# A decoder of two layers on one core: no clearing of weight rows, and sixteen small products moved

### What does this kernel compute?

```python
x = _layernorm(x + _L0_attn_ref(x, ...))            # causal, 16 heads, biases
x = _layernorm(x + _L0_xattn_ref(x, ctx_512, ctx_512))
x = _layernorm(x + _L0_ffn_ref(x, gate_w, W, atoms, expert_atom_weights, importance, mask_idx))
x = _layernorm(x + _L1_attn_ref(x, ...))            # causal, 32 heads, rotary
x = _layernorm(x + _L1_xattn_ref(x, ctx_512, ...))
x = _layernorm(x + _L1_ffn_ref(x, ...))             # 32 experts, 6 of them for each row
```

```python
deltas = softmax(expert_atom_weights) @ atoms        # (8, 64) @ (64, 2048)
weighted = deltas * sigmoid(importance)
out = xt @ W.T + contrib.T                           # contrib: entries placed by mask_idx, 2 experts of 8 for each row
```

```python
d = silu(xs @ w_gate[e]) * (xs @ w_up[e]) @ w_down[e]   # (rows, 256) -> 176 -> 256
```

### Which lines change?

The clearing of T.wd's rows, both parts, is taken out, with the semaphores that announce it and the waits for them on SP and POOL. So that rows 88 to 127 are never read, the down products of both stages, and DVE's copy to G.wd, run over rows 0 to 87 (MH); the clearing of G.hT and ACT's wait for it go too.

The sixteen atom products are issued one at a time: number 2m in `transpose_att(m)`, behind its waits and ahead of the transposes, number 2m+1 in `project_out(m)`, behind its wait and ahead of the projection, for units m = 0 to 7. The first `transpose_att` waits for v at 4 and not 7. PE's transpose of the atom weights moves from (-1, 1) to (0, 0), DVE's copy of it from (0, 0) to (0, 1), the work on the importance to (3, 0), the casts of the indices to (4, 0), and `entry_values` from (1, 0) to (8, 3), where it waits for seventeen steps of eaw_on_pe and no longer two. The core of the diff:

```diff
             T.later_count = 16 * len(later)
-            sp.wait_ge(T.low_cleared, 1)
             sp.wait_ge(placed, ST * 16)
...
                 else:
-                    pe.wait_ge(v, 7)
+                    pe.wait_ge(v, 4)
+                expert_atoms(2 * m)
                 for j in range(KT):
                     last = pe.transpose(M[:, j * 128:(j + 1) * 128], T.att[:, j * 128:(j + 1) * 128], T.ident[:])
...
                 pe.wait_ge(at_copied, nth(m, with_out))
+                expert_atoms(2 * m + 1)
...
-            def expert_atoms():
-                pe.wait_ge(v, 4)
-                for t in range(ST):
-                    last = pe.matmul(M[:, 384 + t * E0:384 + (t + 1) * E0], F.atoms[:, t * 128:(t + 1) * 128], F.eawT[:],
-                                     start=True, stop=True)
-                last.then_inc(eaw_on_pe, 1)
+            def expert_atoms(t):
+
+                if t < ST:
+                    pe.matmul(M[:, 384 + t * E0:384 + (t + 1) * E0], F.atoms[:, t * 128:(t + 1) * 128], F.eawT[:],
+                              start=True, stop=True).then_inc(eaw_on_pe, 1)
...
-                if (w, c) == (-1, 1):
+                if (w, c) == (0, 0):
                     transpose_atoms()
-                if (w, c) == (0, 1):
-                    expert_atoms()
...
-                dve.wait_ge(eaw_on_pe, 2)
+                dve.wait_ge(eaw_on_pe, 1 + ST)
...
-                if (w, c) == (0, 0):
+                if (w, c) == (0, 1):
                     atom_columns()
-                if (w, c) == (1, 0):
+                if (w, c) == (3, 0):
+                    entry_gates()
+                if (w, c) == (4, 0):
+                    places()
+                if (w, c) == (B, 3):
                     entry_values()
...
-            pool.memset(T.wd[64:128, UNITS - LOW:, :, :].rearrange("p u j n -> p (u j n)"), 0.0).then_inc(T.low_cleared, 1)
-            pool.wait_ge(T.low_cleared, 1)
...
-            pool.memset(T.wd[64:128, 0:UNITS - LOW, :, :].rearrange("p u j n -> p (u j n)"), 0.0).then_inc(T.high_cleared, 1)
-            pool.wait_ge(T.high_cleared, 1)
...
-            sp.wait_ge(T.high_cleared, 1)
             T.high_count = load_units(a, T, range(LOW, UNITS), sp, T.high_loaded)
...
-                    last = pe.matmul(share[t % 2][:, 0:D], G.hT[v % 2][:, j * 128:(j + 1) * 128], T.wd[:, UNITS - 1 - v % 2, j, :],
+                    last = pe.matmul(share[t % 2][:, 0:D], G.hT[v % 2][0:MH, j * 128:(j + 1) * 128], T.wd[0:MH, UNITS - 1 - v % 2, j, :],
...
-                    if v == 0:
-                        act.wait_ge(padded, 2)
...
-            for par in range(2):
-                dve.memset(G.hT[par][64:128, :], 0.0).then_inc(padded, 1)
...
-                        for rows, w in ((slice(0, SROWS), lower), (slice(SROWS, 128), G.wd[n % 2][:, j, :])):
-                            last = pe.matmul(down_bank[n % 2][rows, 0:D], G.hT[n % 2][:, j * 128:(j + 1) * 128][:, rows], w,
+                        for rows, w in ((slice(0, SROWS), lower), (slice(SROWS, 128), G.wd[n % 2][0:MH, j, :])):
+                            last = pe.matmul(down_bank[n % 2][rows, 0:D], G.hT[n % 2][0:MH, j * 128:(j + 1) * 128][:, rows], w,
```

More of the change, by code:

```diff
@@ L1000, in atom_weights, with places @@
                 dve.tensor_reduce(F.eawmax[:], F.eaw[:], AX.X, ALU.max, negate=True).then_inc(v, 1)
+            def places():
                 dve.tensor_copy(F.col_f[:], F.idx_col[:]).then_inc(columns_ready, 1)
@@ L1012, in atom_columns, with entry_gates @@
                 dve.tensor_copy(F.eawT[:], M[0:ATOMS, 384:384 + E0]).then_inc(v, 1)
+            def entry_gates():
                 dve.wait_ge(eaw_done, 2)
@@ L1241, in route @@
         step = sem("step")
-        padded = sem("padded")
         chosen_ready = sem("chosen_ready")
@@ L1627, in step @@
                     for j in range(2):
-                        lower = T.wd[:, bass.ds(unit[n] * -1 + (UNITS - 1), 1), j, :].rearrange("p a n -> p (a n)")
-                        for rows, w in ((slice(0, SROWS), lower), (slice(SROWS, 128), G.wd[n % 2][:, j, :])):
-                            last = pe.matmul(down_bank[n % 2][rows, 0:D], G.hT[n % 2][:, j * 128:(j + 1) * 128][:, rows], w,
+                        lower = T.wd[0:MH, bass.ds(unit[n] * -1 + (UNITS - 1), 1), j, :].rearrange("p a n -> p (a n)")
+                        for rows, w in ((slice(0, SROWS), lower), (slice(SROWS, 128), G.wd[n % 2][0:MH, j, :])):
+                            last = pe.matmul(down_bank[n % 2][rows, 0:D], G.hT[n % 2][0:MH, j * 128:(j + 1) * 128][:, rows], w,
                                              start=(j == 0), stop=(j == 1), skip_group_check=True)
@@ L1684, in step @@
                     unit = dve.value_load(G.unit[0:1, SHARE * n + 1:SHARE * n + 2], min_val=0, max_val=UNITS - 1)
-                    dve.tensor_copy(G.wd[n % 2][:], T.wd[:, bass.ds(unit * -1 + (UNITS - 1), 1), :, :].rearrange("p a k n -> p (a k) n")).then_inc(wd_ready, 1)
+                    dve.tensor_copy(G.wd[n % 2][0:MH, :, :].rearrange("p k n -> p (k n)"), T.wd[0:MH, bass.ds(unit * -1 + (UNITS - 1), 1), :, :].rearrange("p a k n -> p (a k n)")).then_inc(wd_ready, 1)
             dve.wait_ge(T.low_loaded, T.low_count)
@@ L1950, in decoder @@
         T.arrays = a
-        T.passed, T.later_loaded, T.low_loaded, T.low_cleared, T.high_loaded, T.high_cleared = (
-            ctx.enter_context(nc.semaphore(n)) for n in ("passed", "later_loaded", "low_loaded", "low_cleared", "high_loaded", "high_cleared"))
+        T.passed, T.later_loaded, T.low_loaded, T.high_loaded = (
+            ctx.enter_context(nc.semaphore(n)) for n in ("passed", "later_loaded", "low_loaded", "high_loaded"))
         attention(nc, (ATTN0, CROSS0, ATTN1, CROSS1), T, F)
```

### What did one profiled run look like?

How to read it: one execution, slowest core, us unless ns; L and a number is a source line. 1 busy time by engine, 2 the same in 40 slices (tenths; PEclk the granted TensorE clock), 3 DMA queues, 4 the chain that set the end, 5 groups by cost and what they waited for, 6 DMA issues and landing times. The chain is left out here.

```text
span 823.2 us, 17923 instructions
## 1 busy us (share of the span) xinstructions
PE 732.6 (89%) x6749; PEld 439.9 (53%) x6749; DVE 461.2 (56%) x1185; ACT 314.9 (38%) x732; POOL 216.8 (26%) x265
## 2 busy tenths in 40 slices
PE   3899987876789999999999998699599999999965
PEld 2687764654334454565656776477344444444434
DVE  5546665966548887565645553279433433333326
ACT  0123333444420102444444443233365555555540
POOL 7000011123300000000000000334456666666512
PEclk9789999999869999999999999689899999999989
DMA  8400000000098000000000000194122222222247
GB/s 272 137 2 2 2 2 2 3 2 3 6 311 260 3 1 0 2 2 2 2 2 2 2 3 2 52 279 144 45 72 84 91 84 89 87 86 88 73 143 246
DMA packets 47544, 55.24 MB, mean 67 GB/s; under 512 B 6918, under 2 KB 42598, under 8 KB 46758
## 3 DMA queue, kind: packets, MB, share of 16 engines
q1 hardware_dynamic: 40390, 36.86, 15.0%
q0 software_dynamic: 6656, 16.85, 6.4%
q10 hardware_dynamic: 416, 0.39, 0.2%
HBM read 41.45 MB, written 12.65 MB: 66 GB/s over the span
## 5 line engine op out<-in xcount | busy, mean ns | idle before, releaser
L682 ACT ACTIVATE pt<-bank 128x512 f32<-128x512 f32 x192 | 104.2, 595 | 206.1 <-PE bank L391 113.2
L379 PE MATMUL bank<-kk,qT 32*128 32x256 f32 x768 | 112.5, 410 | 13.3 <-DVE qs L838 10.4
L838 DVE TENSOR_REDUCE qs<-bank 128x4 f32<-128x512 f32 x128 | 82.3, 685 | 55.2 <-PE bank L379 55.2
L1117 POOL TENSOR_TENSOR rstd<-vare,half 128x1 f32<-128x1 f32 x32 | 18.4, 576 | 353.1 <-DVE vare L901 353.0
L1610 PE MATMUL bank<-wgu,g_xgT 128*64 x256 | 90.6, 477 | 0.0
L1610 PE MATMUL bank<-g_wgu,g_xgT 128*64 128x352 f32 x256 | 90.6, 477 | 0.0
L379 PEld LDWEIGHTS bank<-kk,qT 32*128 32x128 f32 x768 | 69.0, 189 | 40.4 <-issue 30.3
L1575 POOL DMA_INDIRECT out_rows<-g_og,g_out_row x64 | 63.4, 990 | 58.1 <-DVE g_og L1679 55.2
L391 PE MATMUL bank<-qT,kk 32*128 32x512 f32 x256 | 75.9, 670 | 1.7 <-ACT pt L682 1.1
L1630 PE MATMUL bank<-wd,g_hT 128*64 x256 | 68.9, 392 | 0.1
L1630 PE MATMUL bank<-g_wd,g_hT 128*64 128x256 f32 x256 | 68.9, 392 | 0.0
(11 more groups left out here) (255 smaller groups left out, 1421.2 us busy)
## 6 DMA issues: line engine op xcount, KB each, us to landing
g_y<-out_rows SPq DMA_DIRECT2D x16, 384.0 KB, 7.9
wgu<-in_L_ffn_w_gate SPq DMA_DIRECT2D x4, 1408.0 KB
wgu<-in_L_ffn_w_up SPq DMA_DIRECT2D x4, 1408.0 KB
wd<-in_L_ffn_w_down SPq DMA_DIRECT2D x32, 176.0 KB
sparse_table<-f_m_re SPq DMA_DIRECT2D x2, 1024.0 KB, 10.9
f_m_re<-sparse_table SPq DMA_DIRECT2D x2, 1024.0 KB, 6.0
f_idx_row<-in_L_ffn_mask_idx SPq DMA_DIRECT2D x1, 1024.0 KB
x_rows<-x_all SPq DMA_DIRECT2D x1, 1024.0 KB, 4.4
```

Source lines behind the costliest of these rows:

```text
L379: return pe.matmul(bank, q, k, start=first, stop=r == 1, skip_group_check=True)
L682: act.activation(T.pt[2 * (t % 2) + u][:, :], STB[u][:, :], ACT.Exp, scale=own[v].scale).then_inc(exp_done, 1)
L838: dve.tensor_reduce(T.qs[v % 3][:, g:g + 2, 32 * j + 16:32 * j + 18], SB[u][:, :].rearrange("p (g e k) -> p g e k", g=2, e=2), AX.X, ALU.m ...
```

### What were the times without the change?

| what | value |
|---|---|
| median of 3 runs | 826.83 us (826.15 to 834.75) |
| the profiled execution | 825.38 us, span 823.2 us |
| PE busy | 732.6 us, 89% of the span |
| DVE, ACT, POOL busy | 461.2, 314.9, 216.8 us |
| mean granted clock of PE | 0.948 |

### What was predicted before the run?

PE was taken as full nearly everywhere, so time is gained where it idles or runs at 1.2 GHz. Gains of 16.1 us less losses of 2.8, net 13.3, took 826.83 to 813.5 us; range 806.5 to 820.5.

### What happened to the run time?

Run time went down by 1.3%.

The changed kernel took 817.07 us in the median of four runs, beside 828.17 us for the kernel before on the same chip: a ratio of 0.987, with a 95% interval of 0.982 to 0.992, so 1.3% faster. The forecast was 813.5 us and a gain of 13.3 us; the time lies within the range given. The profiled execution took 817.53 us (span 815.7) against 825.38 (823.2) before, 7.85 us less. In the profiled execution nearly every local step came out as forecast, and 5.5 us of the gain are missing.

A forecast was written before the change was run, and what follows sets the result against it.

The forecast's parts named there:

- Clearing before the attention removed: First unit's start: DVE's identity cast no longer held up by POOL's clearing, qT at 13.97 instead of 17.57; gain 3.6 us.
- Rival 4: At the start, the removed clearing is not what holds DVE, so both start terms go: 822.1 us, chance 0.05.
- The clock that goes with it: PE from 17.2 to 30.7 us: with its gap shrunk, runs at full clock instead of 0.50; gain 5.0 us.
- rival 1: The start stays slow: PE still at 0.50, or DVE stands before the sparse loads; 818.5 us, chance 0.13.
- Index casts and transpose moved: Around 32.70 us: PE waits less for the normalised atom weights once cast and transpose are moved; gain 0.9 us.
- The sixteen products: First attention, from 44.2 us: removing the atom products' block gains 3.5 us, avoiding the clock fall behind it 3.1 us.
- The way back: First attention's units: the atom products returning one by one, each unit's first mostly hidden by a wait; 2.4 us lost.
- Rival 2: First attention: the scattered atom products pay in full, by changes of tile shape; 820.2 us, chance 0.12.
- entry_values: First cross attention: its seven DVE instructions stick out of DVE's wait for PE in the new place; 0.4 us lost.
- Clearing in the routing: Expert routing: removing POOL's clearing gains nothing on the path, earlier unit loads hardly matter; 0, between -1 and +1 us.
- Down products over 88 rows: Experts' down products: as many matmuls and columns, DVE's copy at the same price; 0 us.
- Rival 3: Experts: the down product's two halves no longer run side by side over 88 rows; 882 us, chance 0.04.

The follow-up runs named there:

- e1: Kernel before with only the clearing (and its waits) taken out and the down products over 88 rows; atom products stay one block: 833.86 us, ratio 0.9915.
- e4: Changed kernel with the routing's clearing and SP's wait for it put back: 827.07 us, ratio 0.984 to the kernel before.
- e10: Changed kernel with 36 early products of zeros on PE and the atom products in idle places of units 5 to 7: 816.55 us, ratio 0.9832.
- e2: Kernel before with only the sparse weights' edits (scattered atom products, moved transposes, casts and entry_values), every clearing in place: 834.95 us, ratio 0.9934.
- e3: Kernel before with only the down products and DVE's copy over 88 rows: 838.25 us, ratio 0.9971.
- e11: Kernel before, all clearings in place, with 36 products of zeros on PE ahead of the first loads: 827.86 us, ratio 0.9987.
- e9: Changed kernel with 36 products of zeros on PE ahead of the first loads: 820.13 us, ratio 0.987 to the kernel before.
- e12: e7's kernel with nine unused transposes of the identity in PE's short waits at the start: 813.61 us, ratio 0.9805 to the kernel before.
- e5: Changed kernel run again unaltered, as reference: 819.77 us, ratio 0.9859 to the kernel before.
- e6: Changed kernel with each of the sixteen atom products issued twice in a row: 820.56 us, ratio 0.9892 to the kernel before.
- e7: Changed kernel with the sixteen atom products moved to units 5 to 7, where PE stands idle: 815.39 us, ratio 0.9814 to the kernel before.

### Why was the prediction right, and where it was not?

*Clearing before the attention removed (3.6).* Right: qT at 13.80, 3.8 us earlier, the cast 0.23 us; e1 has it too. In e4 to e10, whose clock was not yet up at 14 us, qT starts at 14.2 to 14.4, 3.2 to 3.4 us earlier. Rival 4 is out. The Trainium skill, page "SBUF — State Buffer", section "SBUF: two separate sides", says that DVE and GpSimd (POOL) share a pair of ports that an instruction of one of them holds for its whole length while the other waits; the cast that took 7.70 us, ended 0.09 us behind the clearing and takes 0.23 without it agrees.

*The clock that goes with it (5.0).* This is the step that failed, not in size but in kind. I argued that PE's small waits keep the clock up, "as 30.8 to 44.2 did". There it was up already; here it has first to rise, and whether it does differs from execution to execution. With the clearing gone, nine profiles have the short waits of the start as they are (the changed kernel, e1, e4 to e10). In four the second unit's value product comes at 22.6 to 23.6, in one at 27.1, in four at 27.6 to 27.7 with the third at 40.4 to 40.8, no earlier than the 40.15 of the kernel before. Then nothing of the 8.6 us of both start terms is left at that point: rival 1, with a price of 9 us and not 5, in four of nine. I gave it 0.13. With the clearing in place all four profiles (before, e2, e3, e11) have the bad start, without it four of nine have the good one. What decides it stays open: e9 to e11 miss it, and e12 gives a hint. The Trainium skill, page "TensorE: Matmul & The Clock Gate", section "What's actually happening", says that the gate runs free of the kernel's start, so that its moment of change varies, by half a microsecond either way. It varies in these runs too, but by far more: the clock rises at 13 to 14 us in four of the nine profiles and at 39 in four others, and the price is those 25 us at the lower level.

*Index casts and transpose moved (0.9).* 0.8, shown by e1 (9.23 us, unchanged) against e2 (8.42), both with the clock up.

*The sixteen products.* Block and the fall behind it: 6.1 us to the first output transposes, with the first product already in it, against 6.2; e2 has the same 6.1 with the start as before. The way back cost 2.7 from the first to the eighth unit and 0.3 ahead of it, 3.0 against 2.4 (by my own 0.4 us a unit, five units are 2.0 and not 2.2, and the sum 2.2). In e4, e5 and e9, which have the same program there, the way back is 3.9 to 4.1: the clock is low for 6.8 us in it, and for 3.4 in the changed kernel's profile. The mis-sized part is the first product of each unit: I had it mostly hidden by the wait for the copy, but it delays the transposes by 0.32 and the wait gives back only 0.15. Rival 2 is refuted by e6: the shape costs 0.09 us a product, not twice 0.17.

*entry_values (0.4).* +0.4 from the eighth unit to the last, but this stretch is between 382 and 390 us long in the fourteen profiles, so that the agreement says nothing.

*Clearing in the routing (0).* Here 2.5 us were lost, and I had only a general remark for it ("may move by a few us either way"). From the first gate product to the first gate-up product it is 3.6 to 4.2 us in the profiles of before, e2, e4, e6 and e11 and 6.7 in the nine others. e6 has the changed kernel's routing word for word:

```profile
523.47 1.60 PE L518 MATMUL bank<-x_wo,atT 128*128 128x256 f32 x4 [0.47 <-ACT atT L703]
529.67 4.57 PE L1295 MATMUL bank<-packed,x_all 128*128 128x128 f32 x16 [4.60 <-PEq L107]
534.03 3.76 PE L1300 MATMUL bank<-f_gate,g_xT 128*128 128x32 f32 x32
```

So missing clearing doesn't force the lower level. Four of the five with the routing's clearing have the upper one and only one of nine without, which looks like theory B of e4 (the earlier loads have a part in it). But the split shows already ahead of the routing, where the clearing has not begun. The clock falls at the end of the attention, and the last projection (the first line above), 2.08 us long at the lower level and 1.13 at the upper, tells when: it takes 1.55 to 1.60 us in e2, e4, e6 and e11, the four with gate products of 3.8 us, and in the nine with 6.9 us it takes 1.13, 1.8 or 2.07 to 2.08; e3 is among these although it has the clearing. Only the kernel before, with 2.07 and 4.36, doesn't follow this. That speaks for the timing of the fall, theory A in its general form, but it is a pattern in fourteen profiles and no test; a count over many executions of e4 and of the changed kernel would be one.

*Down products over 88 rows (0).* Right: 189.83 and 189.90 us for the experts, a half's mean 392 ns before and after, and e3. Rival 3 is out.

That the total came near is in part luck. The 6.1 us of the block come in every profile that has these edits; with the other terms of the atoms they are half of the gain in the profiled execution (0.8 + 6.1 - 2.7 - 0.4 = 3.8 of 7.5 us of the span). The other half hangs on the start, and this execution had a good one.

### What carries over to other kernels?

A term that consists of a clock level is a chance, not a number: price its two courses, each from rows, and weigh them, above all at a start where PE is busy in short pieces. Small products that have to be scattered belong into waits that PE has anyway: on a full PE each costs its length and a little more, there all sixteen cost 0.14 us (77.52 against 77.38). And two halves of a change are told apart by stretches, from instruction to instruction, long before their ratios are.

### What was not expected of the hardware?

Two executions of the same instructions with the same waits (0.59 and 0.52 us) ran from 14.7 to 39 us at 2.4 GHz and at 1.2 GHz, e5 and e7. And 7.94 us of unbroken products of zeros did not bring the clock up for the 2.07 us projections right behind them.
